# Fused attention and routed feed-forward layer on eight cores: TensorE's order of work at the first chunks of a query tile, and one accumulator copy for two

## The diff under test

The two accumulators become the halves of one PSUM tensor `accAB`, and the two SBUF targets the halves of one tensor `stAB`; one copy of 1024 columns replaces two of 512, and `s_cp` counts once per query tile instead of twice. In a pair of chunks whose value products begin a new query tile (`fresh`), TensorE's order becomes: scores n+2, first projection steps, scores n+3, second projection steps, the wait for the copy, all eight value products. Before, it was: scores n+2, first projection steps, the wait, four value products, scores n+3, four value products, second projection steps. All other pairs keep their order.

```diff
-        stA = sb(st_w, "stA", 512, F32)
-        stB = sb(st_w, "stB", 512, F32)
+        stAB = sb(st_w, "stAB", 1024, F32)
+        stA, stB = stAB[:, 0:512], stAB[:, 512:1024]
...
-        acc = [ps(pa, f"acc{j}", 512, F32) for j in range(2)]
+        accAB = ps(pa, "accAB", 1024, F32)
+        acc = [accAB[:, 0:512], accAB[:, 512:1024]]
...
+                fresh = a >= 0 and a % 32 == 0 and a > 0
                 if n + 2 < 1024:
                     te.wait_ge(s_P, n + 1)
                     scores(n + 2)
+                if fresh:
+
+                    for two, part, phase, u in plan[0]:
+                        step(g + 1, two, part, phase, u)
+                    te.wait_ge(s_P, n + 2)
+                    scores(n + 3)
+                    for two, part, phase, u in plan[1]:
+                        step(g + 1, two, part, phase, u)
+                    te.wait_ge(s_cp, a // 32)
                 if a >= 0:
                     te.wait_ge(s_P, a + 2)
                     copied(idx[a // 128][("V", (a % 32) // 4)])
                     if a == 0:
                         te.wait_ge(s_lg, 1)
-                    if a % 32 == 0 and a > 0:
-
-                        for two, part, phase, u in plan[0]:
-                            step(g + 1, two, part, phase, u)
-                        plan[0] = []
-                        te.wait_ge(s_cp, 2 * (a // 32))
 
                     values(a, 0, x, x)
                     values(a, 1, 1 - x, x)
                     values(a + 1, 0, x, x)
                     values(a + 1, 1, 1 - x, x).then_inc(s_X, 1)
-                for two, part, phase, u in plan[0]:
-                    step(g + 1, two, part, phase, u)
-                if n + 3 < 1024:
-                    te.wait_ge(s_P, n + 2)
-                    scores(n + 3)
+                if not fresh:
+                    for two, part, phase, u in plan[0]:
+                        step(g + 1, two, part, phase, u)
+                    if n + 3 < 1024:
+                        te.wait_ge(s_P, n + 2)
+                        scores(n + 3)
                 if a >= 0:
                     te.wait_ge(s_X, p)
                     values(a, 0, 1 - x, x)
                     values(a, 1, x, x)
                     values(a + 1, 0, 1 - x, x)
                     values(a + 1, 1, x, x).then_inc(s_V, 1)
-                for two, part, phase, u in plan[1]:
-                    step(g + 1, two, part, phase, u)
+                if not fresh:
+                    for two, part, phase, u in plan[1]:
+                        step(g + 1, two, part, phase, u)
...
-                ve.tensor_copy(out=stA[:, :], in_=acc[0][:, :]).then_inc(s_cp, 1)
-                ve.tensor_copy(out=stB[:, :], in_=acc[1][:, :]).then_inc(s_cp, 1)
+                ve.tensor_copy(out=stAB[:, :], in_=accAB[:, :]).then_inc(s_cp, 1)
```

More of the change, by code:

```diff
@@ L961, in _ @@
             te.wait_ge(s_E, n_ve)
-            te.wait_ge(s_cp, 64)
+            te.wait_ge(s_cp, 32)
             for tt in range(16):
@@ L1383, in divide @@
                 if step == 0:
-                    ve.wait_ge(s_cp, 2 * q + 2)
+                    ve.wait_ge(s_cp, q + 1)
                     ve.tensor_copy(out=sums[0:64, :], in_=stA[64:128, :])
```

## What the kernel has to compute

```python
Q, K, V = proj(Wq, bq), proj(Wk, bk), proj(Wv, bv)      # (4, 16, 4096, 64)
scores = einsum('bhqd,bhkd->bhqk', Q, K) / sqrt(64)
attn = softmax(scores, axis=-1)
out = einsum('bhqk,bhkd->bhqd', attn, V)
out = layernorm(relu(out.reshape(B, S, D) @ Wo + bo))
# result: x + out + ffn(layernorm(x)); ffn routes each token to one of 8 experts
```

## Where the time went without the edit

| what | before |
|---|---|
| median time of 3 runs | 1863.91 us (1863.17 to 1867.79) |
| the profiled execution: time, span of its slowest core | 1862.12 us, 1860.5 us |
| TensorE (PE) busy over the span | 1700.1 us, 91% |
| ScalarE (ACT) busy over the span | 1351.5 us, 73% |
| VectorE (DVE) busy over the span | 725.3 us, 39% |
| exponentials, L1112 (ACT) | 1024 instructions, 1061.0 us |
| value products, L893 (PE) | 4096 instructions, 627.6 us |
| score products, L882 (PE) | 2048 instructions, 405.4 us |
| accumulator copy `stA`, L1377 (DVE) | 32 instructions, mean 692 ns |

### Its profile

How to read it: one execution, slowest core, us unless ns; L and a number is a source line. 1 busy time by engine, 2 the same in 40 slices (tenths; PEclk the granted TensorE clock), 3 DMA queues, 4 the chain that set the end, 5 groups by cost and what they waited for, 6 DMA issues and landing times.

```text
span 1860.5 us, 43159 instructions; the slowest of 8 cores (1846.6 to 1860.5 us)
## 1 busy us (share of the span) xinstructions
PE 1700.1 (91%) x15752; PEld 979.2 (53%) x15752; DVE 725.3 (39%) x1332; ACT 1351.5 (73%) x1540; POOL 322.3 (17%) x357
## 2 busy tenths in 40 slices
PE   5888998999989999999999997889799999999995
PEld 4774454454554454554554553334466666666652
DVE  5662354354354353353452453318303223323133
ACT  4767998999999999999999999995533332233210
POOL 2110000001000000000000000001232434533335
PEclk9889999999999999999999999999899999999998
DMA  8883334335545445445444446644876666665712
GB/s 229 236 208 67 69 70 75 69 70 86 103 76 102 70 70 86 69 79 88 69 71 69 69 70 156 153 101 160 279 251 200 228 203 214 215 216 195 234 68 98
DMA packets 54063, 243.95 MB, mean 131 GB/s; under 512 B 8160, under 2 KB 8672, under 8 KB 51552
## 3 DMA queue, kind: packets, MB, share of 16 engines
q0 software_dynamic: 25056, 137.91, 35.7%
q1 hardware_dynamic: 28368, 102.84, 17.3%
q10 hardware_dynamic: 432, 0.35, 0.1%
HBM read 295.59 MB, written 105.91 MB: 216 GB/s over the span
## 4 chain that ended last, share of the span: by engine, by line
PE 84%; issue 5%; DVE 5%; ACT 2%; DMA 2%; POOL 0%; DVEq 0%; ACTq 0%; POOLq 0%
PE acc L893 24%; PE sc L882 14%; PE zp L692 14%; PE yp L705 11%; PE fb L794 8%; PE fb L799 5%; PE yp L971 3%; PE fb L809 1%; DVE stA L1377 1%; DVE stB L1378 1%; PE fb L759 1%; PE lgp L843 1%; PE tp L829 1%; ACT xnf L1078 1%; DMA small<-small_c 1%
## 5 line engine op out<-in xcount | busy, mean ns | idle before, releaser
L1112 ACT ACTIVATE P<-sc,negm 128x1024 bf16<-128x1024 f32 x1024 | 1061.0, 1125 | 37.5 <-PE sc L882 32.4
L893 PE MATMUL acc<-P,V 64*128 64x512 bf16 x4096 | 627.6, 377 | 30.5 <-DVE stB L1378 28.8
L882 PE MATMUL sc<-QT,KT 64*128 64x512 bf16 x2048 | 405.4, 379 | 49.9 <-issue 29.8
L692 PE MATMUL zp<-xeT,w1r 128*128 128x288 bf16 x2048 | 291.3, 288 | 11.8 <-ACT hT L1018 11.8
L1018 ACT ACTIVATE hT<-zp,small 128x288 bf16<-128x288 f32 (+2 forms) x256 | 119.9, 469 | 243.2 <-PE zp L692 240.1
L893 PEld LDWEIGHTS acc<-P,V 64*128 64x128 bf16 x4096 | 224.6, 94 | 132.4 <-issue 55.9
L705 PE MATMUL yp<-wo,hT 128*128 128x512 bf16 x1088 | 271.5, 379 | 0.2 <-issue 0.2
L882 PEld LDWEIGHTS sc<-QT,KT 64*128 64x128 bf16 x2048 | 123.3, 93 | 269.1 <-issue 238.5
L692 PEld LDWEIGHTS zp<-xeT,w1r 128*128 128x128 bf16 x2048 | 201.3, 98 | 106.4 <-issue 12.8
L617 POOL DMA_DIRECT2D w1bf<-w_c x128 | 62.9, 492 | 899.8 <-ACT P L1112 899.8
L794 PE MATMUL fb<-xnT,wqkv 64*128 64x512 bf16 x1344 | 215.9, 379 | 2.8 <-DVE KT L1234 0.2
(11 more groups left out here) (146 smaller groups left out, 1259.1 us busy)
## 6 DMA issues: line engine op xcount, KB each, us to landing
w1bf<-w_c POOLq DMA_DIRECT2D x128, 512.0 KB, 5.6
w1r<-w1bf SPq DMA_DIRECT2D x128, 512.0 KB, 4.4
xt<-xseq SPq DMA_DIRECT2D x32, 512.0 KB, 6.1
xb_scr<-xnf POOLq DMA_DIRECT2D x16, 512.0 KB, 7.9
wo2bf<-wo_c POOLq DMA_DIRECT2D x16, 512.0 KB, 5.6
wo<-wo2bf SPq DMA_DIRECT2D x16, 512.0 KB, 5.0
res_scr<-rt SPq DMA_DIRECT2D x16, 512.0 KB, 3.2
xn_scr<-xnf POOLq DMA_DIRECT2D x16, 256.0 KB, 7.1
```

What stands on the lines that cost most here:

```text
L692: ins = te.matmul(zp[z % 2][:, 0:CAP], w1r[k % 8][:, kc * 256 + (ic % 2) * 128:kc * 256 + (ic % 2 + 1) * 128], xeT[:, kc * XR + lo:kc * XR ...
L882: ins = te.matmul(sc[n % 2][:, h * 512:(h + 1) * 512], KT[g % 2][h * 64:(h + 1) * 64, c * 128:(c + 1) * 128], QT[g % 2][h * 64:(h + 1) * 6 ...
L893: return te.matmul(acc[h][:, :], V[(n // 128) % 2][lo:lo + 64, c * 192 + h * 64:c * 192 + h * 64 + 128], P[n % 6][lo:lo + 64, h * 512:(h + ...
L1112: se.activation(out=P[n % 6][:, :], in_=sc[n % 2][:, :], func=AF.Exp, bias=negm[g % 2][:, :], scale=0.125).then_inc(s_P, 1)
```

## A guess before measuring

ScalarE's exponentials were taken to pace the attention stage, TensorE close behind. A boundary gains about 1.06 - 0.43 - 0.15 = 0.5 us; thirty-one at 0.45 us give about 14 us: 1850 us, range 1838 to 1858.

## On the chip

Change in run time: -0.47%.

With the change the kernel takes 0.9953 of the time before (95% interval 0.9932 to 0.9974): 0.9953 x 1865.13 = 1856.4 us, 8.8 us less (4.9 to 12.7 us). The plain median of its four runs, 1881.21 us, holds two executions in which one die ran slower at a lower granted clock; the comparison uses the other two, 1857.23 and 1855.54 us.

The account below looks back on a forecast made before the run.

Parts of the forecast that it names:

- the order of TensorE's work: Attention tile boundary: next scores did not need the accumulators, only stood behind TensorE's wait; moving them gives ScalarE one more chunk.
- ScalarE's idle time is lost for good: Attention stage: ScalarE never catches up, so all of about 14 us over thirty-one boundaries lies on the path.
- the single copy saves less than 0.1 us: Accumulator copy at a boundary: two copies take 1.28 us overlapped, one of double width about 1.2 us.
- the price of the new order: One chunk after a boundary: scores n+4 come 0.43 us later, plus 0.1 to 0.2 us of exposed wait.
- The chunk: ScalarE at a boundary: one more chunk of exponentials in hand during the copy, about 1.06 us.
- The four products more: TensorE after a boundary: scores n+4 stand behind eight value products instead of four, 0.43 us more.
- The second set's wait: TensorE's value products at a boundary: second four wait exposed for the first four, estimated 0.1 to 0.2 us.
- 0.65 us of idle time at a boundary: ScalarE's wait for scores before the change: an ordinary boundary costs about 26.1/40 = 0.65 us.
- the one long wait shrinks by 0.5 us: The long boundary wait, 6.3 us for ScalarE and 5.5 us for TensorE, shrinks by only the same 0.5 us.
- The rival, that the eight products in a row leave TensorE behind and make each boundary 0.2 us slower: Attention boundaries: TensorE, 92% busy, falls behind for several chunks, giving 1870 us; slower by over 0.3% had chance 0.04.

## Afterwards

### Why the forecast had the direction and the cause right, and the gain too high

The forecast was 1850 us, 14 us faster, in a range of 1838 to 1858; measured is 1856.4 us, 8.8 us faster (4.9 to 12.7). A boundary is the place where TensorE's value products begin a new query tile and have to wait until VectorE has emptied the accumulators; each core has 31 of them.

**The main cause is the order of TensorE's work.** Scores of the next chunk no longer stand behind the wait for the accumulators, so ScalarE, whose exponentials set the pace of the attention stage, has one more chunk to work on while VectorE empties them. With the new order alone, the two copies kept, the kernel took 0.9957 (0.9925 to 0.9988) of the time before, as much as with the whole change (0.9957, 0.9937 to 0.9977, on the same chip). With the single copy alone and the old order it took 0.9993 (0.9956 to 1.0030), which the times do not tell from no change. The traces do: from the first exponential of one query tile to that of the next it is 33.985 us before, 33.930 with the single copy alone, 33.804 with the new order alone and 33.75 with both (means of eight cores and 23 tiles). Of the 0.24 us that the whole change takes off a boundary the order gives 0.18 and the copy 0.05 to 0.06.

**That ScalarE's idle time is lost for good: right, as far as the traces tell.** The forecast let all of the saved idle time arrive at the end of the kernel. From the first exponential to the last it is 1096.2 us before and 1088.9 us after, and from the start of the last exponential to the end of the span 603.0 us before and 603.4 us after, as means of eight cores. In the executions of the other kernels and in the second one of the whole change this last part took 603.4 to 605.7 us, so it is known to some 2 us and no closer.

**That the single copy saves less than 0.1 us: right.** From the start of the copying to the next value products it saves 0.05 or 0.06 us at the boundaries read, in the old order (1.43 to 1.38 us) as in the new one (1.54 to 1.48 us).

**What was mis-sized is the price of the new order.** The forecast gave a boundary one chunk of 1.06 us. From that it took back 0.43 us, for the eight value products that now stand before the next scores instead of four, and 0.1 to 0.2 us, because the products run in two sets of four of which the second waits for the first. That left 0.5 us, taken as 0.45, and idle times of ScalarE of 0.1 to 0.2 us. It measures otherwise at a boundary of the last group of heads. There TensorE has no projection steps to do, the matmuls for the next group's Q, K and V that otherwise stand between the chunks:

- The chunk is worth 1.01 us (32.27 us for 32 exponentials there). Where projection steps run the starts of two exponentials lie further apart, 1.04 us on the mean of the third to seventh group.
- The four products more cost 0.43 us, as foreseen.
- The second set's wait costs 0.32 us, about twice the estimate: the sets start 0.76 us apart, and the second takes 0.42 us to the next scores. With that wait removed, by four products on all 128 rows in place of eight on 64, ScalarE's idle time there fell from 0.38 to 0.15 us and the kernel took 0.9904 (0.9881 to 0.9927) of the time before. The Trainium skill, page PSUM — Partial Sum Buffer, section PSUM bank collisions raise a hardware error, says that different row tiles cannot access the same PSUM bank at the same time and that the software must see to it; that is what the wait is for, and no run here broke it.
- The new order lets go 0.10 us later after the copy's end (0.25 instead of 0.15 us), which was not foreseen. The single copy gives 0.05 us back.

The sum, 1.01 - 0.43 - 0.32 - 0.10 + 0.05 = 0.21 us, is what the traces show: idle time 0.59 us before, 0.38 us after. Where V projection steps now run between the scores and the products it fell less, from 0.74 to 0.59 us. Over all boundaries but the long one the listed idle time fell from 0.68 to 0.52 us, and the time from one query tile to the next by the 0.24 us given above (means of eight cores). The second is the larger because an exponential that waits for nothing starts about 0.1 us before the one ahead of it ends, and what is lost of that overlap is not listed as idle time.

The larger price stood in the trace before. The old order had the same wait between the sets, with the scores of one chunk in between, and at the first boundary (core 3) the sets started 0.76 us apart there too:

```profile
196.45 0.61 PE L893 MATMUL acc<-P,V 64*128 64x512 bf16 x4 [0.46 <-DVE stB L1378]
196.88 0.39 PE L882 MATMUL sc<-QT,KT 64*128 64x512 bf16 x2
197.21 0.61 PE L893 MATMUL acc<-P,V 64*128 64x512 bf16 x4
```

The forecast named no row for its 0.1 to 0.2 us. Its 0.65 us of idle time at a boundary came out near the measured 0.68 us partly by luck: it spread 26.1 us over 40 waits, of which 30 are at boundaries.

**That the one long wait shrinks by 0.5 us: wrong.** At one boundary VectorE computes the routing slots before it can empty the accumulators, and ScalarE's idle time there went from 6.26 to 6.53 us (core 0 of both). Most of the reason stands in the granted clock. Busy time by engine in stretches around that wait, before and then after (columns: stretch, length, PE, PEld, DVE, ACT, POOL busy, granted TensorE clock, DMA share, GB/s):

```profile
298.20:303.50 5.30, 0.00 (x0) 0.00 (x0) 3.27 (x15) 0.64 (x1) 0.00 (x0) 0.89 0.16 26
303.50:308.00 4.50, 4.46 (x22) 1.83 (x24) 2.74 (x4) 2.23 (x2) 0.00 (x0) 0.50 0.00 0
```

```profile
299.80:304.80 5.00, 0.12 (x2) 0.00 (x0) 3.32 (x13) 1.27 (x2) 0.00 (x0) 0.88 0.05 8
304.80:309.00 4.20, 4.00 (x19) 1.39 (x21) 2.45 (x4) 1.11 (x1) 0.00 (x0) 0.50 0.00 0
```

After TensorE had stood for 5.51 us before and 4.93 us after, its granted clock was 0.50, the lower level of 1.2 GHz, in both kernels. The products that the change put ahead of the next scores run at that level. TensorE's timeline there, before and then after:

```profile
303.54 1.04 PE L893 MATMUL acc<-P,V 64*128 64x512 bf16 x4 [5.51 <-DVE stB L1378]
304.34 0.66 PE L882 MATMUL sc<-QT,KT 64*128 64x512 bf16 x2
```

```profile
304.85 1.04 PE L894 MATMUL accAB<-P,V 64*128 64x512 bf16 x4 [4.93 <-DVE stAB L1384]
306.03 1.04 PE L894 MATMUL accAB<-P,V 64*128 64x512 bf16 x4
306.84 0.66 PE L883 MATMUL sc<-QT,KT 64*128 64x512 bf16 x2
```

From the first products to the next scores it is 0.80 us before and 1.99 us after: 1.19 us more, which is more than the 1.01 to 1.06 us that the chunk in hand is worth. The first products also began later after the copy's end there, 0.45 instead of 0.15 us; why, no run shows.

**The rival, that the eight products in a row leave TensorE behind and make each boundary 0.2 us slower: did not happen.** After the late scores TensorE takes up its rhythm again, and in the last group ScalarE works through the 32 chunks between two boundaries without another pause that the trace lists.

### What to carry to other kernels

In an engine that keeps program order, look at what stands behind a wait and does not need it; moving it ahead is worth one piece of the pacing engine's work, less what the moved work then delays. Price that delay as the whole distance to the next piece: the work that now stands before it, the waits inside that work which used to come after it, and a lower clock if the engine has been idle. Here a wait of 0.32 us, which had stood behind the next scores and came to stand before them, ate nearly a third of the 1.01 us gained. The trace before can show such a wait: look at the distance between the starts of the two pieces, not at the idle time between them.

### What the runs showed of the hardware that had not been expected

- A VectorE copy from PSUM of 1024 f32 columns takes 1.22 us and two of 512 take 1.28 us end to end (each 0.69, the second starting 0.6 us after the first). They overlap so much that joining them saves only about 0.06 us.
- Four value products on all 128 rows took 0.96 us to the next matmul on 64 rows, against 0.86 us for the same work as eight on 64 rows without a wait (two sets of 0.43 us). Coming straight from matmuls on 64 rows they also started about 0.1 us later (0.55 instead of 0.45 us after the V projection steps' start).
- From one profiled execution to another the first exponential began at 153.7 to 156.3 us (means of eight cores), before anything that the changes touch. A single span carries 2 to 3 us of such scatter. The stage's own length was steadier (1088.9 and 1087.7 us in two executions of the whole change), and the distance from one query tile's exponentials to the next's steadier still (33.750 and 33.753 us).
